# A four-layer graph network on eight cores: the hand-overs between layers in another order

**Trace summary.** One profiled execution on the slowest core, in us unless ns is written; L12 is line 12 of the kernel. 1 busy time (PEld: TensorE's weight loads), 2 busy tenths in 40 slices (PEclk: granted clock), 3 DMA queues, 4 the chain that ended last, 5 costly groups with the idle time before them and its releaser, 6 DMA issues. The chain is left out here.

```text
span 217.0 us, 4945 instructions; the slowest of 8 cores (215.6 to 217.0 us)
## 1 busy us (share of the span) xinstructions
PE 186.9 (86%) x1709; PEld 126.2 (58%) x1731; DVE 172.2 (79%) x511; ACT 104.8 (48%) x161; POOL 127.2 (59%) x119
## 2 busy tenths in 40 slices
PE   6768889989999989888989989799998879787693
PEld 6435557658543436444546666556587766576683
DVE  2769994486699679778887887898998988999842
ACT  2175557433326544544555757221365734555461
POOL 3443465270643977878786599045488962038690
PEclk9999999999999999999999999999999999999999
DMA  4999200000111122100000000000000000000001
GB/s 120 250 328 309 40 0 3 3 2 0 33 44 42 44 52 53 37 0 3 3 2 3 0 3 3 0 0 3 2 0 0 3 0 0 6 0 0 24 27 48
DMA packets 8632, 8.08 MB, mean 37 GB/s; under 512 B 2208, under 2 KB 7584, under 8 KB 8608
## 3 DMA queue, kind: packets, MB, share of 16 engines
q1 hardware_dynamic: 8608, 7.76, 12.8%
HBM read 5.65 MB, written 0.52 MB: 28 GB/s over the span
## 5 line engine op out<-in xcount | busy, mean ns | idle before, releaser
L1431 POOL TENSOR_TENSOR p_lo<-p 128x1024 f16<-128x1024 f32 (+1 forms) x36 | 59.6, 1664 | 30.3 <-ACT p L938 30.1
L938 ACT ACTIVATE p<-bank 128x1024 f32<-128x1024 f32 (+1 forms) x48 | 42.2, 882 | 35.1 <-PE bank L663 22.4
L1469 POOL TENSOR_TENSOR p<-p,mask_t 128x512 f32<-128x512 f32 x28 | 32.3, 1180 | 15.7 <-DVE p L1310 15.3
L816 PE MATMUL bank<-v,adj_sb 128*128 128x129 f32 x256 | 35.5, 285 | 5.4 <-ACT adj_sb L968 4.7
L816 PEld LDWEIGHTS bank<-v,adj_sb 128*128 128x128 f32 x256 | 30.9, 191 | 9.8 <-issue 5.5
L1191 DVE CUSTOM_DVE_ANT_0 junk<-bank,mask_a 128x512 bf16<-128x512 f32 x40 | 26.4, 688 | 9.5 <-PE bank L619 8.8
L968 ACT ACTIVATE adj_sb<-p,s_col 128x512 f32<-128x512 f32 x32 | 23.1, 721 | 21.3 <-POOL p L1469 16.3
L1191 DVE CUSTOM_DVE_ANT_0 junk<-bank,mask_a,mx_half 128x512 bf16<-128x512 f32 x40 | 28.6, 748 | 3.4 <-PE bank L619 2.0
L1310 DVE SCALAR_TENSOR_TENSOR p<-adj_sb,s_fall,bank 128x512 f32<-128x512 f32 x28 | 19.8, 742 | 1.1 <-PE bank L799 1.1
L708 PEld LDWEIGHTS bank<-v,p 128*128 128x128 bf16 x256 | 16.4, 97 | 7.1 <-issue 4.8
L708 PE MATMUL bank<-v,p 128*128 128x66 f16 x256 | 18.4, 191 | 2.3 <-DVE p_lo L1197 0.7
(11 more groups left out here) (156 smaller groups left out, 366.7 us busy)
## 6 DMA issues: line engine op xcount, KB each, us to landing
adj_sb<-in_adj SPq DMA_DIRECT2D x8, 512.0 KB, 10.9
x_sb<-in_x SPq DMA_DIRECT2D x2, 256.0 KB, 4.0
st_k<-high SPq DMA_DIRECT2D x16, 32.0 KB, 1.8
st_q<-high SPq DMA_DIRECT2D x16, 32.0 KB, 1.9
out<-x_sb SPq DMA_DIRECT2D x4, 128.0 KB, 1.8
w_v<-in_v SPq DMA_DIRECT2D x4, 64.0 KB, 6.8
st_k<-low SPq DMA_DIRECT2D x8, 32.0 KB, 1.9
st_q<-low SPq DMA_DIRECT2D x8, 32.0 KB, 1.9
```

Source lines behind the costliest of these rows:

```text
L816: last = pe.matmul(bank[:, bk, col:col + VW], p_gat[:, gat_step(layer, s) % P_PLACES, tile_cols(n)], values[:, kt], start=first, stop=(kt ...
L938: act.activation(p32[:, at, 0:width], flat, ACT.Exp, scale=scale).then_inc(exp_done, 1)
L1431: pool.tensor_tensor(p_lo[:, at, cols], p32[:, at, cols], p_hi[:, at, cols], ALU.subtract)\
L1469: pool.tensor_tensor(at, at, mask_t[:, kt, cols_of(hf)], ALU.add).then_inc(zm_pool, 1)
```

**Timings so far.**

| | before |
|---|---|
| time, median of 3 runs | 219.69 us (219.06 to 219.85) |
| time of the profiled execution | 218.77 us |
| its span, slowest core | 217.0 us (cores 215.6 to 217.0) |
| busy PE / DVE / POOL / ACT | 186.9 / 172.2 / 127.2 / 104.8 us |
| granted TensorE clock, mean by core | 0.998 to 1.000 |

**Computes.**

```python
h = relu(layernorm(x));  x = x + L0(h)    # softmax(mask(h Ws (h Wt)^T)) (h Wc)
h = relu(layernorm(x));  x = x + L1(h)    # 4 heads of 32, masked softmax(q k^T / sqrt(32)) v, then Wo, bo
h = relu(layernorm(x));  x = x + L2(h)    # graph attention
h = relu(layernorm(x));  x = x + L3(h)    # graph attention
# L2: h = layernorm((h * node_weights + node_bias + h) W) * gamma + beta
#     e = leaky_relu(s1[:, None] + s2[None, :], 0.2),  s1 = h a1, s2 = h a2
#     elu(softmax(mask(e)) h + h)
# L3: h = h W, the same e, softmax(mask(e)) h
```

**Modification.**

- Layer 0 to 1: two S1 items move ahead of the rows of the second half; FOLD comes after them and the low parts (QL) of the first half after the rows; QK(1,1,0) gets a held bank; the transposes of the second half go in two pairs of tiles, as does the projection QK(1,1,1); the filling products there are 4, 3 and 4 instead of 5, 2, 3 and 5. The copies of the high parts to the stacked operands are issued as soon as these are ready, and in another order.
- Second halves of layers 2 and 3: statistics in pairs of tiles, the rows by ScalarE (negated, with the sign taken back in the relu) instead of DVE, transposes and relu in pairs, and in layer 2 the projected values in pairs. The filling products become 2 instead of 3 in layer 2 and 6, 2 and 5 instead of 2, 1 and 2 in layer 3.
- Layers 2 and 3: exponent 10 ahead of DIV; layer 2: exponent 15 ahead of ELU; layer 3: CB of the second half one step later.
- Masks of steps 8 and 9 of the graph-attention layers are GpSimd's before and after; the diff leaves them alone.

```diff
-ACT_ROWS = ((2, 0),)
+ACT_ROWS = ((2, 0), (2, 1), (3, 1))
+BY_PAIRS = ((1, 1), (2, 1), (3, 1))
+STATS_BY_PAIRS = ((2, 1), (3, 1))
...
-    put(("QK", 1, 1, 0), ("QK", 1, 0, 0), ("LN", 1, 1), ("QL", 1, 1, 0), ("QL", 1, 0, 0), ("V", 1, 0), ("FOLD",), ("WARM", 5, 4))
-    put(("NR", 1, 1), ("T", 1, 1), ("FOLD2",), ("BIAS", 0), *s1(1, 0, 0, 0), ("WARM", 2, 4), ("QK", 1, 1, 1), *s1(1, 0, 1, 0))
-    put(*s1(1, 0, 2, 0), *s1(1, 0, 3, 0), ("V", 1, 1), *s1(1, 0, 0, 1), *s1(1, 0, 1, 1), ("WARM", 3, 3), *s1(1, 0, 2, 1))
-    put(*s1(1, 0, 3, 1), ("WARM", 5, 3), ("M", 1, 0), ("QL", 1, 1, 1), ("VL", 1, 0), ("VL", 1, 1))
+    put(("QK", 1, 1, 0), ("QK", 1, 0, 0), ("LN", 1, 1), ("V", 1, 0), *s1(1, 0, 0, 0), *s1(1, 0, 1, 0), ("FOLD",), ("WARM", 4, 3))
+    put(("NR", 1, 1), ("TP", 1, 1, 0), ("TP", 1, 1, 1), ("FOLD2",), ("BIAS", 0), ("QL", 1, 1, 0), ("QL", 1, 0, 0))
+    put(("QK", 1, 1, 1), *s1(1, 0, 2, 0), *s1(1, 0, 3, 0), ("V", 1, 1), *s1(1, 0, 0, 1), *s1(1, 0, 1, 1), ("WARM", 3, 3), *s1(1, 0, 2, 1))
+    put(*s1(1, 0, 3, 1), ("WARM", 4, 3), ("M", 1, 0), ("QL", 1, 1, 1), ("VL", 1, 0), ("VL", 1, 1))
...
-            put(("LN", 2, 1), ("WARM", 12), ("NR", 2, 1), ("T", 2, 1), ("WARM", 3), *g[0][0][2:], g[1][0][0], ("V", 2, 1))
+            put(("LN", 2, 1), ("WARM", 12), ("NR", 2, 1), ("TP", 2, 1, 0), ("TP", 2, 1, 1), ("WARM", 2), *g[0][0][2:], g[1][0][0],
+                ("VP", 1, 0), ("VP", 1, 1))
...
-            put(("T", 3, 1), ("SB", 3, 0), ("VC", 3, 0), *g[0][0][0:3], ("WARM", 2), ("SC", 3, 1), ("SV", 3, 1), ("WARM", 1))
-            put(("SB", 3, 1), ("SA", 3, 0), g[0][0][3], ("V", 3, 1), *g[0][1], ("WARM", 2), ("C", 3, 0), g[1][0][0])
+            put(("TP", 3, 1, 0), ("TP", 3, 1, 1), ("SB", 3, 0), ("VC", 3, 0), *g[0][0][0:3], ("WARM", 6), ("SC", 3, 1), ("SV", 3, 1), ("WARM", 2))
+            put(("SB", 3, 1), ("SA", 3, 0), g[0][0][3], ("V", 3, 1), *g[0][1], ("WARM", 5), ("C", 3, 0), g[1][0][0])
...
-        ahead[10] = [("DIV", layer, 0, 0), *exponent(10), ("DIV", layer, 0, 1), *exponent(11), *exponent(12)]
+        ahead[10] = [*exponent(10), ("DIV", layer, 0, 0), *exponent(11), ("DIV", layer, 0, 1), *exponent(12)]
...
-        ahead[13] = [("ELU", 0)] * (layer == 2) + exponent(15)
+        ahead[13] = exponent(15) + [("ELU", 0)] * (layer == 2)
...
-            if s == T:
+            if s == (T if layer == 2 else T + 1):
                 put(("CB", layer, 1))
...
-HELD_BANK = {("QK", 0, 1, 0): 3, ("QK", 0, 1, 1): 4, ("T", 1, 0): 5, ("T", 1, 1): 3, ("QK", 1, 1, 1): 4, ("V", 1, 0): 6,
+HELD_BANK = {("QK", 1, 1, 0): 4, ("QK", 0, 1, 0): 3, ("QK", 0, 1, 1): 4, ("T", 1, 0): 5, ("TP", 1, 1, 0): 3, ("TP", 1, 1, 1): 7, ("QK", 1, 1, 1): 4, ("V", 1, 0): 6,
...
-            for h in range(2):
-                stack(1, 0, h)
-                stack(0, 0, h)
-            for h in range(2):
-                stack(1, 1, h)
+            stack_high(1, 0, 0)
+            stack_high(0, 0, 0)
+            stack_low(1, 0, 0)
+            stack_low(0, 0, 0)
+            stack_high(1, 1, 0)
+            stack(1, 0, 1)
+            stack_low(1, 1, 0)
+            stack(0, 0, 1)
+            stack(1, 1, 1)
...
+            def transpose_pair(layer, hf, pair):
+                bk = take("TP", layer, hf, pair)
+                for n in range(2):
+                    t = hf * HT + 2 * pair + n
+                    pe.wait_ge(ln_ready, HT * (nth("NR", layer, hf) - 1) + 2 * pair + n + 1)
+                    last = pe.transpose(bk[:, tile_cols(n)], hn[:, t], ident_f[:])
+                last.then_inc(wk_full, 1)
+
+            def project_pair(hf, pair):
+                bk = take("VP", hf, pair)
+                pe.wait_ge(h_ready, turned(2, hf, pair))
+                for n in range(2):
+                    last = pe.matmul(bk[:, tile_cols(n)], h_t[:, tile_cols(hf * HT + 2 * pair + n)], w_sb["v2"][:],
+                                     start=(n == 0), stop=(n == 1), skip_group_check=True)
+                last.then_inc(wk_full, 1)
...
+                if (i, hf) == (1, 1) and layer == 1:
+                    pe.wait_ge(qk_ready, nth("QL", 1, 1, 0))
+                    for pair in range(2):
+                        pe.wait_ge(h_ready, turned(1, 1, pair))
+                        at = slice(pair * 2 * P, (pair + 1) * 2 * P)
+                        last = pe.matmul(bk[:, at], weight[:], h_t[:, HALF + at.start:HALF + at.stop], start=(pair == 0),
+                                         stop=(pair == 1), skip_group_check=True)
+                    last.then_inc(wk_full, 1)
+                    return
...
                 for n in range(HT):
                     t = hf * HT + n
+                    if n % 2 == 0:
+                        act.wait_ge(var_ready, counted(layer, hf, n // 2 if (layer, hf) in STATS_BY_PAIRS else 1))
                     act.activation(hn[:, t], x_sb[:, t], ACT.Identity, bias=mean_var[:, hf, n, 0:1], scale=-1.0)\
                         .then_inc(ln_ready, 1)
```

More of the change, by code:

```diff
@@ L217 @@
 SCHEDULE = make_schedule()
-ON_WORK_BANKS = ("FOLD", "T", "QK", "V", "TURN", "S1", "M", "OT", "WO", "SB", "SA", "SC", "FOLD2", "CM")
+ON_WORK_BANKS = ("FOLD", "T", "TP", "QK", "V", "VP", "TURN", "S1", "M", "OT", "WO", "SB", "SA", "SC", "FOLD2", "CM")
 WORK = [item for item in SCHEDULE if item[0] in ON_WORK_BANKS]
@@ L225, in nth, with turned, counted @@
     return [x for x in SCHEDULE if x[0] == item[0]].index(item) + 1
-HELD_BANK = {("QK", 0, 1, 0): 3, ("QK", 0, 1, 1): 4, ("T", 1, 0): 5, ("T", 1, 1): 3, ("QK", 1, 1, 1): 4, ("V", 1, 0): 6,
+TURNED = [item for item in SCHEDULE if item[0] in ("T", "TP")]
+STATS = [item[1:] for item in SCHEDULE if item[0] == "LN"]
+def turned(layer, hf, pair=1):
+    return TURNED.index(("TP", layer, hf, pair) if (layer, hf) in BY_PAIRS else ("T", layer, hf)) + 1
+def counted(layer, hf, pair=1):
+    rows = STATS[:STATS.index((layer, hf)) + 1]
+    return sum(2 if x in STATS_BY_PAIRS else 1 for x in rows) - (1 - pair)
+HELD_BANK = {("QK", 1, 1, 0): 4, ("QK", 0, 1, 0): 3, ("QK", 0, 1, 1): 4, ("T", 1, 0): 5, ("TP", 1, 1, 0): 3, ("TP", 1, 1, 1): 7, ("QK", 1, 1, 1): 4, ("V", 1, 0): 6,
              ("V", 1, 1): 5, ("V", 0, 0): 5, ("QK", 0, 0, 1): 6,
@@ L432, in wait_released @@
         def wait_released(eng, kind, *at):
-            if kind == "T":
-                eng.wait_ge(h_ready, nth(kind, *at))
+            if kind in ("T", "TP"):
+                eng.wait_ge(h_ready, turned(*at))
             elif kind == "QK":
@@ L440, in wait_released @@
             elif kind == "V" and at[0] == 2:
-                eng.wait_ge(raw_ready, at[1] + 1)
+                eng.wait_ge(raw_ready, 1)
+            elif kind == "VP":
+                eng.wait_ge(raw_ready, 2 + at[1])
             elif kind == "V":
@@ L514, in _, with stack_high, stack_low @@
                     sp.dma_start(w_sb[name][:], w[name]).then_inc(w_in[layer], 16)
-            def stack(i, hf, h):
[L518 to L523, removed]
+            def stack_high(i, hf, h):
+                sp.wait_ge(hi_ready, nth("QK", 1, i, hf))
+                rows, dst = slice(h * DH, (h + 1) * DH), (st_q, st_k)[i][h]
+                for n in (0, 1) if i == 0 else (0, 2):
+                    sp.dma_start(dst[n * DH:(n + 1) * DH, cols_of(hf)], high1[i][rows, cols_of(hf)])\
+                        .then_inc(st_in[i][h][hf], 16)
+            def stack_low(i, hf, h):
+                sp.wait_ge(qk_ready, nth("QL", 1, i, hf))
+                rows, dst = slice(h * DH, (h + 1) * DH), (st_q, st_k)[i][h]
+                n = 2 if i == 0 else 1
+                sp.dma_start(dst[n * DH:(n + 1) * DH, cols_of(hf)], low1[i][rows, cols_of(hf)])\
+                    .then_inc(st_in[i][h][hf], 16)
+            def stack(i, hf, h):
+                stack_high(i, hf, h)
+                stack_low(i, hf, h)
             def store(hf, pair):
@@ L576, in project_qk @@
                     pe.wait_ge(w_in[1], 16 * 5)
-                pe.wait_ge(h_ready, nth("T", layer, hf))
                 weight = w_sb[("q", "k")[i] + str(layer)]
+                if (i, hf) == (1, 1) and layer == 1:
[7 more added lines that the diff above has]
+                    return
+                pe.wait_ge(h_ready, turned(layer, hf))
                 pe.matmul(bk, weight[:], h_t[:, cols_of(hf)], start=True, stop=True).then_inc(wk_full, 1)
@@ L750, in score_columns @@
                 pe.wait_ge(folded, 1)
-                pe.wait_ge(h_ready, nth("T", layer, hf))
                 pair = w_s2[:, 4:6] if layer == 2 else w_s3[:]
                 for n in range(HT):
+                    if n % 2 == 0:
+                        pe.wait_ge(h_ready, turned(layer, hf, n // 2 if (layer, hf) in BY_PAIRS else 1))
                     last = pe.matmul(bk[:, 2 * n:2 * n + 2], h_t[:, tile_cols(hf * HT + n)], pair, start=(n == 0),
@@ L839, in _ @@
                     transpose_rows(*at)
+                elif kind == "TP":
+                    transpose_pair(*at)
+                elif kind == "VP":
+                    project_pair(*at)
```

(38 more changed lines are left out.)

**Forecast.** Vector engine and its feeding products were taken to bound the hand-over, GpSimd's masks the second halves of graph-attention layers. Sum: +2.6 - 0.9 - 1.15 = about +0.5 us, giving 220.2 us, range 218.0 to 221.6.

**Outcome.** Slower: a run takes 3.2% more time than it did.

| | before | after |
|---|---|---|
| time, median | 219.38 us (217.89 to 219.85, 4 runs) | 226.65 us (225.43 to 232.16, 4 runs) |
| ratio | | 1.0325, 95% interval 1.0244 to 1.0406 |
| spans of the cores, profiled execution | 215.6 to 217.0 us | 221.0 to 225.4 us |
| mean granted TensorE clock of the cores | 0.998 to 1.000 | 0.962 to 0.985 |

The kernel is slower by 3.25%, or 7.3 us.

What follows compares the result with a forecast made beforehand.

Steps and rivals of the forecast that it cites:

- That FOLD must wait for the second low part, and that the transposes stand behind it: Layer 0 to 1: FOLD waits on rotated banks, transposes start near 60.6 us instead of 56.72; net 2.6 us later.
- about 4.2 us: Layer 0 to 1: DVE's time without work, where it had 0.87 and 1.05 us before.
- TensorE is granted full speed throughout, so filling products can only cost time: Whole kernel: TensorE's clock stays full, so filling products bring no gain; no term for a clock fall.
- The shifted rotation of the banks: Start of layer 1: with early high-part copies, unblocks first steps; about 218.0 us; faster by over 0.5% given chance 0.25.
- Gain of 1.15 us at the end of layer 2 by putting the last exponent ahead of ELU, and exponent 10 ahead of DIV: End of layer 2: last mask starts without the idle 1.02 us; with reordered DIV some 1.15 us gained.
- Gain of 0.9 us at the head of layer 2: Head of layer 2: rows leave DVE (0.88 us), paired values close idle 0.50 us, filling products return about half a microsecond.
- Layer 3, no gain: Layer 3: ACT's rows in pairs gain perhaps 0.2 us, taken away by filling products ahead of the score columns (2 to 6).
- The later CB changes nothing that ends last: Layer 3, second half: moving CB later has no effect on the end; no time was assigned to it.

**Why the prediction was wrong.**

The change made the kernel slower by 7.3 us (219.38 to 226.65 us). The main cause: at the hand-over from layer 0 to 1, FOLD (a group of small products on TensorE) waits 3.41 us for a bank, and in this idle time or right behind it TensorE loses its full clock on all eight cores. On core 6, whose times are given here unless another is named, it then does the work that all engines wait for at 1.2 GHz until after 64 us. With the wait left in but 16 filling products put into it, the clock stayed full there and the kernel took 223.44 us; with the whole hand-over put back it took 219.5 us. So, against before, the wait with what follows from the new order in layer 1 is worth some 1.7%, and the fall of the clock at the hand-over brings it to 3.25%.

**That FOLD must wait for the second low part, and that the transposes stand behind it: right.** It was read from the rule of the three rotated banks and the order of the list, and the trace has it as an idle time of 3.41 us on TensorE, ended by the low part on DVE. The size was right too, as long as the clock stays full; the forecast was 2.6 us net. With the clock kept full by filling products, the first key scores of layer 1 came 15.1 us after the anchor (the start of the second high part, which ScalarE copies as layer 1 begins) instead of 12.5 us, and DVE stood idle for 4.01 us where "about 4.2 us" was forecast.

**"TensorE is granted full speed throughout, so filling products can only cost time": this is the step that failed.** The full clock of the kernel before was not a given of the chip; the filling products upheld it. Taking 7 of them out of the kernel before, and changing nothing else, made it 2.9% slower (226.57 us), with cores at clock 0.50 behind an idle time of 1.20 us. The prediction had itself found what holds TensorE up, and then priced the work behind it at the speed that it had before: the fall of the clock was a term of nothing in its sum. In the changed kernel four filling products took 1.87 us instead of about 1.0, and the first key scores came 17.7 us after the anchor: 2.6 us more than the wait and the order explain.

The Trainium skill, "TensorE: Matmul & The Clock Gate", section "A second HAM failure mode: psum-queue depth-cycling", describes a kernel whose TensorE micro-idles between groups of products as it cycles through PSUM banks, and loses and regains its clock. The traces agree that short idle times are enough: with FOLD moved behind the transposes and the low parts, which left TensorE idle for 0.48 and 0.87 us, seven of eight cores fell, and the kernel took 231.52 us. Filling these places as well, with 8 more products, brought it to 223.56 us.

**"The shifted rotation of the banks" as a possible help: the sign was wrong.** The held bank took one item out of the rotation of three, and from there on every item of layer 1 stood on another bank. The first value product of layer 1 then waited 0.96 instead of 0.35 us, and at this second idle time five of eight cores of the changed kernel fell to the low clock again. With FOLD moved further down the list and the idle places of the hand-over filled, five cores still fell there, and the kernel took 223.56 us; with FOLD and FOLD2 out of the rotation as well, which puts the later items back on their banks, none did and it took 220.27 us. That is no gain over before: the rest of the new order still costs, as the 219.5 us with the old hand-over and the same layers 2 and 3 shows.

**Gain of 1.15 us at the end of layer 2 by putting the last exponent ahead of ELU, and exponent 10 ahead of DIV: right.** The last eight masks took 9.80 us without a gap instead of 10.86 us.

**Gain of 0.9 us at the head of layer 2: too high.** The gated values came 1.1 us earlier relative to the layer's input, but the statistics of the values ended only 0.14 us earlier (7.70 us after the input instead of 7.84). One operation of 8 columns on DVE (s_col) took 0.90 us instead of 0.17, and ended at the same moment as a product of GpSimd of 1.26 us that was under way (152.57 + 0.90 = 153.47 us against 152.19 + 1.26 = 153.45 us); it did so again with the hand-over put back (0.91 us). That the two contend is argued from these times, and was not tried by a run.

**Layer 3, no gain: right in kind.** The first reduction came 0.24 us earlier, but DVE then waited 0.51 us for the score columns, which stand behind six filling products instead of two. By the trace, this is where more filling products did cost time: the first exponents of the layer started 10.02 us after the last addition to x had ended, instead of 9.66 us.

**"The later CB changes nothing that ends last": right for the time, but it missed the clock again.** With it TensorE's two idle times of 1.24 and 1.14 us in layer 3 became one of 1.95 us, and with the hand-over put back four of eight cores fell to the low clock around it, where none did before. That cost 0.1 to 0.2 us by the trace; that the one idle time is the reason was not tried by a run.

All together layers 2 and 3 gave 0.8 us by the trace (55.1 instead of 55.9 us between first and last value product; 1.06 + 0.14 - 0.36 = 0.84) and, with the hand-over put back, a ratio of 0.9979 (0.9954 to 1.0004), which is no more than can just be told from nothing.

What stays open: why the low clock lasted until 64 us in one case and until 86 us in another, and why cores with the same idle times fared differently. On four cores of the changed kernel the clock fell once more between 132 and 141 us; on none with the banks put back, but no run was made to find the idle time behind it.

**What to carry to other kernels.**

Look at a full granted clock as something that the schedule pays for: wherever a change lets TensorE stand idle, even for a microsecond, reckon the work behind it at half the clock too, and try filling products there before judging the new order. Before moving an item in a list with rotated buffers, ask what it will have to wait for at its new place and what stands behind it in program order; and count how many places the rotation of all later items shifts. An item that moves can also join two idle times of TensorE into one. With eight cores the time is that of the slowest, so a fall that meets one core in eight costs as much as one that meets all.

**What was not expected of the hardware.**

- Idle times of TensorE of 0.48 and 0.87 us, with 1.1 us of work between them, were followed by the granted clock of 0.50 on seven of eight cores; one idle time of 1.20 us was followed by it on some cores and not on others.
- Once low, the clock stayed at 0.50 from about 59 to 86 us on a core whose TensorE was busy 3.6 to 4.0 us in each 4 us. On that core the span was 229.0 us, against 220.0 us on a core of the same execution that kept the clock through the hand-over.
- A DVE operation on 128x8 took 0.90 us instead of 0.17 us beside an operation of GpSimd, and ended within 0.02 us of it.
